# Graph layers on eight cores: a new load phase, hubs ranked in two pairs, and six output tiles added to x in output memory by DMA

## The diff under test

The first tile of x is loaded, normalized and multiplied in halves, the transposed weights are copied back one half at a time, and ScalarE runs one small function before its first work. Two of the four f32 tiles become f16 pairs. Column sums and ranking are done for samples 0 and 1, then for 2 and 3, in the same PSUM bank. The orders of work on the engines are new. For six of the eight output tiles SyncE copies x to the output by a DMA from memory to memory; the product with bias 2 is written to SBUF (four by ScalarE, two by VectorE), and GpSimd's queue issues a DMA that adds it to the output. The last two tiles are as before.

```diff
-    H_F32 = ((0, 0), (0, 1), (1, 0), (1, 1))
+    H_F32 = ((0, 0), (0, 1))
     G_F32 = ()
-    RAW = (0, 1)
-    ASIDE = (0, 1, 2, 3)
+    RAW = (0,)
+    ASIDE = ((0, 0), (0, 1), (1, 0), (1, 1), (2, 0), (2, 1), (3, 0), (3, 1))
     GROUPS = ((0, 1), (2, 3))
+
+    RANKS = ((0, 1), (2, 3))
+    ACC = ((0, 0), (0, 1), (1, 0), (1, 1), (2, 0), (2, 1))
+    assert all(len(group) == len(RANKS[0]) for group in RANKS)
+    RANK_OF = {n: z for z, group in enumerate(RANKS) for n in group}
...
-        PE_ORDER = (('bias',), ('warm', 9), ('raw',), ('bound_row',),
-                    ('weights',), ('gemm1_k0', 0, 0), ('gemm1_k0', 0, 1), ('bound_all',),
-                    ('colsum', 0), ('gemm1_k1', 0, 0), ('colsum', 1), ('gemm1_k1', 0, 1),
-                    ('colsum', 2), ('gemm1_k0', 1, 0), ('colsum', 3), ('gemm1_k1', 1, 0),
-                    ('gemm1', 1, 1), ('gemm1', 2, 0), ('hubs', 0), ('gemm1', 2, 1),
+        PE_ORDER = (('warm', 12), ('bias',), ('raw',), ('bound_row',),
+                    ('weights',), ('first',), ('colsum', 0), ('gemm1_k1', 0, 0),
+                    ('colsum', 1), ('gemm1_k1', 0, 1), ('gemm1_k0', 1, 0), ('bound_all',),
+                    ('gemm1_k1', 1, 0), ('gemm1_k0', 1, 1), ('colsum', 2), ('gemm1_k1', 1, 1),
+                    ('colsum', 3), ('gemm1', 2, 0), ('hubs', 0), ('gemm1', 2, 1),
                     ('gemm1', 3, 0), ('gemm1_k0', 3, 1), ('hubs', 1), ('gemm1_k1', 3, 1),
-                    ('gemm2', 0, 0), ('flag',), ('gemm2', 0, 1), ('gemm2', 1, 0),
+                    ('gemm2', 0, 0), ('gemm2', 0, 1), ('flag',), ('gemm2', 1, 0),
                     ('gemm2', 1, 1), ('gemm2', 2, 0), ('gemm2', 2, 1), ('gemm2', 3, 0),
                     ('gemm2', 3, 1))
...
-            sp.dma_start(x_sb[:, 0, 0], x[0, 0:P, :]).then_inc(x_in[0][0], 16)
+            sp.dma_start(x_sb[:, 0, 0, 0:HALF], x[0, 0:P, 0:HALF]).then_inc(x_half, 16)
+            sp.dma_start(x_sb[:, 0, 0, HALF:N], x[0, 0:P, HALF:N]).then_inc(x_in[0][0], 16)
             sp.dma_start(adj_sb[:, :, :], adj.rearrange("(m p) s -> p m s", p=P)).then_inc(in_adj, 16)
             for n, k in TILES[1:]:
                 sp.dma_start(x_sb[:, n, k], x[n, k * P:(k + 1) * P, :]).then_inc(x_in[n][k], 16)
 
+            for n, m in ACC:
+                sp.wait_ge(s_h[n][m], 1)
+                sp.dma_start(out[n, m * P:(m + 1) * P, :], x[n, m * P:(m + 1) * P, :]).then_inc(s_copied, 16)
             stores = 0
             for n in range(B):
                 for m in range(KT):
+                    if (n, m) in ACC:
+                        continue
...
+            if ACC:
+                sp.wait_ge(s_added, 16 * len(ACC))
...
+            def add_to_output(n, m):
+
+                pool.wait_ge(s_copied, 16 * len(ACC))
+                pool.wait_ge(s_o[n][m], 1)
+                pool.dma_start(out[n, m * P:(m + 1) * P, :], result[:, n, m], accum_op=ALU.add
+                               ).then_inc(s_added, 16)
+
             hubs = {}
             norm(0, 0)
             bound()
             norm(0, 1)
             norm(1, 0)
             norm(1, 1)
+            h_high(1, 0)
+            norm(2, 0)
             norm(2, 1)
-            norm(2, 0)
-            h_high(2, 1)
+            h_low(1, 1)
+            h_high(2, 0)
+            norm(3, 0)
             norm(3, 1)
-            norm(3, 0)
-            h_low(2, 1)
             scales()
-            h_low(2, 0)
+            hubs[0] = hub_registers(pool, 0)
             hubs[1] = hub_registers(pool, 1)
-            hubs[0] = hub_registers(pool, 0)
+            gather(pool, hubs[0], 0)
             gather(pool, hubs[1], 1)
+            h_high(3, 0)
+            h_low(3, 0)
+            hubs[3] = hub_registers(pool, 3)
             hubs[2] = hub_registers(pool, 2)
-            gather(pool, hubs[0], 0)
-            hubs[3] = hub_registers(pool, 3)
+            gather(pool, hubs[2], 2)
             gather(pool, hubs[3], 3)
-            gather(pool, hubs[2], 2)
             hub_values(0)
             set_hubs(0, hubs[0])
+            g_high(1, 0)
             hub_values(1)
-            g_high(1, 1)
             set_hubs(1, hubs[1])
+            g_high(2, 0)
             hub_values(2)
+            add_to_output(0, 0)
             set_hubs(2, hubs[2])
             hub_values(3)
+            add_to_output(0, 1)
+            add_to_output(1, 0)
+            add_to_output(1, 1)
             set_hubs(3, hubs[3])
+            add_to_output(2, 0)
+            add_to_output(2, 1)
...
+            nc.scalar.activation(preload[:, :], eps_t[:, :], ACT.Copy)
...
+            def product_back(n, m):
+
+                act.wait_ge(s_scales, 1)
+                act.wait_ge(s_bias_t, 1)
+                act.wait_ge(s_gemm2, pieces_done(n, m) + NH)
+                nc.scalar.activation(result[:, n, m], unit("gemm2", n, m)[:, :, :].rearrange("p a n -> p (a n)"),
+                                     ACT.Identity, scale=sc2[:, m:m + 1], bias=b2_t[:, m:m + 1]
+                                     ).then_inc(s_o[n][m], 1)
+
...
+            def h_half():
+
+                act.wait_ge(s_norm[0][0], 1)
+                nc.scalar.activation(h_f32[:, 0, 0, 0:HALF], x_sb[:, 0, 0, 0:HALF], ACT.Relu,
+                                     bias=nmr[:, 0, 0:1], scale=rstd[:, 0, 0:1],
+                                     accum_out=half_sum[:, 0:1]).then_inc(s_half, 1)
+
             def h_tile(n, k):
 
                 act.wait_ge(s_norm[n][k], 1)
+                if (n, k) == TILES[0]:
+
+                    nc.scalar.activation(h_f32[:, n, k, HALF:N], x_sb[:, n, k, HALF:N], ACT.Relu,
+                                         bias=nmr[:, n, k:k + 1], scale=rstd[:, n, k:k + 1],
+                                         accum_out=half_sum[:, 1:2]).then_inc(s_h[n][k], 1)
+                    return
...
-            raw_back()
+            h_half()
+            raw_back(1)
             weights_scaled()
+            raw_back(0)
             h_tile(0, 0)
             weights_high()
-            add_bias2(0, 0)
             h_tile(0, 1)
             h_tile(1, 0)
             h_tile(1, 1)
+            h_high(1, 1)
+            h_tile(2, 0)
+            set_aside(0, 0)
             h_tile(2, 1)
-            add_bias2(1, 0)
-            h_tile(2, 0)
+            h_high(2, 1)
+            colsum_back(0)
+            h_tile(3, 0)
             h_tile(3, 1)
-            h_tile(3, 0)
-            h_high(2, 0)
-            colsum_back()
-            add_bias2(0, 1)
-            add_bias2(2, 1)
-            h_high(3, 0)
-            add_bias2(1, 1)
+            set_aside(0, 1)
             h_high(3, 1)
+            set_aside(1, 0)
+            colsum_back(1)
+            set_aside(1, 1)
+            set_aside(2, 0)
+            g_tile(0, 1)
+            g_tile(1, 0)
+            g_tile(0, 0)
+            g_high(0, 0)
+            set_aside(2, 1)
+            g_tile(1, 1)
+            g_high(1, 1)
+            g_tile(2, 0)
+            set_aside(3, 1)
+            product_back(0, 0)
+            g_tile(2, 1)
+            g_tile(3, 0)
+            g_high(2, 1)
+            g_tile(3, 1)
+            add_bias2(3, 0)
+            g_high(3, 1)
+            g_high(3, 0)
+            product_back(1, 1)
+            product_back(2, 0)
             add_bias2(3, 1)
-            set_aside(2, 0)
-            g_tile(0, 0)
-            g_tile(0, 1)
-            g_high(0, 0)
-            g_high(0, 1)
-            g_tile(1, 1)
-            g_tile(1, 0)
-            g_high(1, 0)
-            set_aside(3, 0)
-            set_aside(3, 1)
-            g_tile(2, 0)
-            g_tile(2, 1)
-            g_high(2, 1)
-            g_high(2, 0)
-            g_tile(3, 1)
-            g_tile(3, 0)
-            g_high(3, 1)
-            add_bias2(2, 0)
-            add_bias2(3, 0)
+            product_back(2, 1)
...
+            def product_back(n, m):
+
+                dve.wait_ge(s_gemm2, pieces_done(n, m) + NH)
+                V.tensor_scalar(result[:, n, m], unit("gemm2", n, m)[:, :, :].rearrange("p a n -> p (a n)"),
+                                sc2[:, m:m + 1], b2_t[:, m:m + 1], ALU.mult, ALU.add).then_inc(s_o[n][m], 1)
...
+            weights_low()
+            h_low(1, 0)
+            bn_part(3, 1, 0)
+            bn_part(3, 0, 1)
             bound_largest()
             bound_power()
             bound_inverse()
-            bn_end(1, 1)
-            bn_part(2, 1, 0)
-            bn_part(2, 1, 1)
-            bn_end(2, 1)
-            bn_part(2, 0, 0)
-            bn_part(2, 0, 1)
-            bn_end(2, 0)
-            bn_part(3, 1, 0)
             bn_part(3, 1, 1)
-            bn_part(3, 0, 0)
+            bn_end(3, 0)
+            rank_quarters(0)
             bn_end(3, 1)
-            bn_part(3, 0, 1)
-            bn_end(3, 0)
-            weights_low()
+            rank_values(0)
             bound_copy()
-            set_aside(0, 0)
-            set_aside(0, 1)
-            rank_quarters()
-            rank_values()
-            rank_places()
```

(190 more changed lines are left out.)

26 lines of the change are left out of this document (15 added, 11 removed).

## The computation

```python
h = jnp.maximum(_layernorm(x, axis=-1), 0.0)           # x (32, 256, 1024); adj (256, 256) is both weights
return x + _L0_gnn_ref(h, adj, b1, adj, b2)

def _construct_adj(x, k):                              # k = 8, N = 1024 nodes
    fv = x.mean(axis=1)
    nf = fv / jnp.linalg.norm(fv, axis=1, keepdims=True)
    sim = nf[:, :, None] * nf[:, None, :]
    _, idx = jax.lax.top_k(sim, k + 1)
    idx = idx[..., 1:]                                 # in effect the same 8 "hub" nodes for every row
    adj = zeros.at[b_ix, r_ix, idx].set(1.0)
    return jnp.maximum(adj, swapaxes(adj, 1, 2)) with ones on the diagonal

def _gc(x, adj, W, b):
    return jnp.einsum('bij,bjh->bih', adj / deg, x @ W.T + b)

xr = jnp.swapaxes(x, 1, 2)
h = jax.nn.relu(_gc(xr, adj, W1, b1))
h = _gc(h, adj, W2, b2)
return jnp.swapaxes(h, 1, 2)
```

## Baseline

| | before |
|---|---|
| median of three runs | 78.83 us (78.36 to 79.16) |
| the profiled execution's own time | 78.08 us |
| its span, slowest core | 76.3 us |
| spans of the eight cores | 75.1 to 76.3 us |
| mean granted clock, by core | 0.935 to 0.975 |
| PE busy | 62.4 us (82%) |
| DVE busy | 54.1 us (71%) |
| ACT busy | 45.2 us (59%) |
| POOL busy | 32.0 us (42%) |
| HBM read, written | 4.46 MB, 4.19 MB |

### One profiled run, no edit

The page is one execution under the profiler, slowest core; times in us unless marked ns, Lnnn a source line. Parts: engine busy times, 40 slices in busy tenths (PEclk is TensorE's granted clock), DMA queues, the critical chain, the costliest instruction groups (busy, mean ns, idle before and its releaser), DMA issues.

```text
span 76.3 us, 1122 instructions; the slowest of 8 cores (75.1 to 76.3 us)
## 1 busy us (share of the span) xinstructions
PE 62.4 (82%) x294; PEld 30.7 (40%) x294; DVE 54.1 (71%) x124; ACT 45.2 (59%) x61; POOL 32.0 (42%) x133
## 2 busy tenths in 40 slices
PE   0049942899999999999719999999999999999700
PEld 0049912443334334443216334644444444444500
DVE  4618599589946423895925949479999999996700
ACT  0000069999999901999941999989999970000000
POOL 5001615727588989003597040482198810500000
PEclk9999999999999999999999569999999999999999
DMA  0899999971000000000000000000005192099852
GB/s 1 269 168 275 288 342 337 307 292 60 0 0 0 0 0 9 4 0 4 0 0 0 0 4 0 0 0 0 9 32 243 60 402 92 28 395 400 287 208 79
DMA packets 3025, 8.76 MB, mean 115 GB/s; under 512 B 324, under 2 KB 840, under 8 KB 3016
## 3 DMA queue, kind: packets, MB, share of 16 engines
q1 hardware_dynamic: 3008, 8.65, 33.6%
q10 hardware_dynamic: 8, 0.00, 0.0%
HBM read 4.46 MB, written 4.19 MB: 113 GB/s over the span
## 4 chain that ended last, share of the span: by engine, by line
PE 70%; ACT 5%; DVE 5%; DMA 4%; POOLq 4%; issue 4%; POOL 2%; ACTq 1%; DVEq 0%
PE ps_ring L1099 27%; PE ps_ring L1069 27%; PE ps_ring L1146 5%; PE ps_cs L1033 5%; DMA bias_rows<-b 4%; POOLq L299 3%; PE ps_mv L1130 2%; POOL hub_h L307 2%; DVE rank_idx L755 2%; ACT L500 2%; ACT h_f L519 2%; PE ps_ring L1023 1%; ACT w_scaled L494 1%; DVE best L742 1%; ACT w_raw L500 1%
## 5 line engine op out<-in xcount | busy, mean ns | idle before, releaser
L1099 PE MATMUL ps_ring<-g_split,w_t 128*128 128x512 f16 (+1 forms) x102 | 21.1, 367 | 0.0
L1069 PE MATMUL ps_ring<-h_f,w_raw 128*128 128x512 f32 x32 | 16.9, 670 | 0.2 <-ACT h_f L519 0.2
L1099 PEld LDWEIGHTS ps_ring<-g_split,w_t 128*128 128x128 f16 x102 | 9.9, 98 | 10.8 <-issue 0.3
L1069 PE MATMUL ps_ring<-h_split,w_t 128*128 128x512 f16 x48 | 12.5, 421 | 0.0
L828 DVE SCALAR_TENSOR_TENSOR h_f<-ps_ring,sc,x_sb 128x512 f32<-128x512 f32 (+1 forms) x17 | 11.2, 712 | 1.1 <-PE ps_ring L1099 1.0
L692 DVE BATCH_NORM_STATS2 stats<-x_sb 128x6 f32<-128x512 f32 x16 | 10.2, 671 | 2.1 <-DMA x_sb<-x 2.0
L819 DVE SCALAR_TENSOR_TENSOR g_split<-g_f,hub_g,g_split 128x1024 f16<-128x1024 f32 x8 | 10.0, 1276 | 0.0
L519 ACT ACTIVATE h_f<-x_sb,nmr,rstd 128x1024 f32<-128x1024 f32 x8 | 9.8, 1231 | 0.2 <-POOL nmr L373 0.2
L1069 PEld LDWEIGHTS ps_ring<-h_f,w_raw 128*128 128x128 f32 x32 | 6.4, 213 | 8.6 <-issue 8.6
L719 DVE COPY g_f<-ps_ring 128x1024 f32<-128x1024 f32 x5 | 6.0, 1223 | 4.5 <-PE ps_ring L1069 4.5
L531 ACT ACTIVATE x_sb<-x_sb,bias_t 128x1024 f32<-128x1024 f32 x8 | 8.9, 1134 | 0.0
(11 more groups left out here) (98 smaller groups left out, 64.7 us busy)
## 6 DMA issues: line engine op xcount, KB each, us to landing
x_sb<-x SPq DMA_DIRECT2D x8, 512.0 KB, 10.3
out<-h_f SPq DMA_DIRECT2D x6, 512.0 KB, 2.8
out<-h_f SPq DMA_DIRECT2D x3, 256.0 KB, 2.7
adj_sb<-adj SPq DMA_DIRECT2D x1, 256.0 KB, 6.2
out<-h_f SPq DMA_DIRECT2D x2, 128.0 KB, 3.1
bias_rows<-b ACTq DMA_DIRECT2D x2, 1.0 KB
```

The source lines that it names most:

```text
L1069: ins = MM(unit("gemm1", n, m)[:, hf], w[:, m * P:(m + 1) * P], src[:, hf * HALF:(hf + 1) * HALF], start=k == 0 and z == 0, stop=k == KT - ...
L1099: ins = MM(place(n, m, cols), w[:, m * P:(m + 1) * P], src[:, cols], start=z == 0, stop=z == len(terms) - 1)
```

## Measured

Slower: a run takes 11.1% more time than it did.

The changed kernel takes 87.19 us (87.08 to 87.60), where the kernel before takes 78.82: a ratio of 1.111 (95% interval 1.107 to 1.116), slower by 11%. The profiled execution took 87.08 us. Two executions of the last experiment (76.53 and 77.43 us) fell in a slower state that a program on all eight cores shows now and then, and are left out.

What follows compares the result with a forecast made beforehand. TensorE was taken to bound the kernel. Savings of 1.7 + 2.4 + 2.1 + 1.8 = 8.0 us, cut to 5.5 by layer 2's start, less 0.9 for new waits: 78.83 - 4.6 = 74.2 us, range 71.3 to 78.0.

Steps and rivals of the forecast that it cites:

- the tail of the sum: End of kernel: last accumulation issued some 4 us before layer 2 ends, landing in 5 us or so, hidden or about a microsecond.
- The strongest way to slower: Output adds: a third of 375 GB/s, 3.1 MB taking 25 us from about 54, end near 82 us; slower chance 0.10.
- The load phase: Start of kernel: first product from 14.20 to about 12.5 us by preload and halves; f16 products save another 2.4 us.
- the four replaced pairs: Load phase: four of eight f32 pairs become f16, 1.3 us instead of 1.98 each, saving 4 x 0.6 = 2.4 us.
- its gain of 1.7: Load phase: first product starting at about 12.5 us instead of 14.20, counted as 1.7 us.
- Hub products at 34 us: Hub ranking: hubs done near 34 us, where the hub products were at 39.79 before.
- The wait for the gather and the slow records behind it: Hub ranking: TensorE's 2.09 us idle and 1.8 us excess over 30 records should mostly go, first pair ranked eight microseconds earlier.
- Hubs to layer 2, and layer 2: After the hub products: 11.3 us of other engines' work, layer 2 starting near 45.5 and staying dense at 21 us.
- the 5.5: Whole kernel: about 5.5 us left of the 8.0 us sum, as layer 2 could start near 45.5 and no earlier.
- the allowance for new waits: Whole kernel: 0.9 us taken off the gain for new waits, leaving 4.6 us.

Runs made afterwards that it cites:

- the last experiment: Kernel without adding and with the bias transpose first, plus a VectorE wait for the last tile's scale before its search: 75.27 and 76.17 us, ratios 0.956 and 0.968.

## Review

### Why the prediction was wrong

The forecast was 74.2 us, 4.6 under the kernel before; the kernel took 87.19, 8.4 over it, outside the range of 71.3 to 78.0.

**Main cause: adding to output memory.** The prediction let the last accumulation (a DMA that adds the product to x in the output) land in about 5 us and cost at most a microsecond. The six adds took 12.6 us to land in the median and up to 17.4. With the same DMAs storing instead of adding, same queue, 864 packets and 3.15 MB (six output tiles then lack x), they landed in 4.1 us and the kernel took 77.34 us: the adding costs 9.9 us, of which up to 0.5 can be the difference of two chips. The packets of the adding queue took 19.8 us of all 16 DMA engines (159 GB/s), the storing ones 8.0 (394 GB/s). The adds and the stores among them filled the engines from 65 to 80 us, nine of these after the last compute engine had ended, and the last plain stores of 128 KB landed 12.7 us after issue instead of 3.1. The Trainium skill, DMA: Bandwidth & Descriptors, "Issuing engines are not separate DMA queues", says that DMAs of all issuing engines run on the same 16 DMA engines and interleave; the trace agrees, as SyncE's plain stores were delayed by GpSimd's adds.

The step that failed is the tail of the sum, the landing of the last accumulation. Its issue was forecast rightly, 4 us before layer 2 ends (66.42 and 70.48 us). Nothing in the trace before held an adding DMA, so the landing of 5 us was a guess, and a plain store was no measure for it. The strongest way to slower had the mechanism, and was given a chance of 0.10. Its sizes were off both ways: 125 GB/s and a start at 54 us, where 159 GB/s and 56.94 were measured. It put the end near 82 and the time was 87.19, as the second add was only issued at 61.27 and the DMA engines were a third busy from 55 to 60 us.

**The relief of VectorE was worth nothing.** With all outputs made and stored as before and the rest of the change kept, the kernel took 77.21 us, the same as with the storing DMAs (77.34). The prediction put no gain for it in its sum, and none came.

**The load phase.** Six f16 products took 1.46 us where a pair of f32 halves took 1.98, so the four replaced pairs gave 2.1 us of the forecast 2.4. The first product was forecast near 12.5 us and came at 14.70, later than the 14.20 of before. TensorE's order put the bias transpose behind twelve warming products, and VectorE's statistics stand behind the bias copy in its order: they started at 8.89 us. TensorE was then idle for 3.66 us, its granted clock fell to 0.50, and the first eight records took 5.23 us. With the bias transpose ahead, and no adding, the statistics started at 4.11 us, TensorE was idle for 0.68 us and kept a clock of 1.00, the first product came at 11.17, the eight records took 3.60, and the kernel took 76.25 us instead of 77.21. So the order of one small transpose, which the prediction did not weigh, made a loss of 0.5 us of its gain of 1.7.

**Hub products at 34 us.** They came at 36.52. From the first product to them lie 21.8 us, near the 21.5 that the forecast times imply, so the late first product (2.2 us after its forecast) is most of this miss of 2.5. TensorE's own work set the time: it was busy without a gap from 25 to 35 us and waited 0.37 us for the gather. The wait for the gather and the slow records behind it went about as forecast (2.09 to 0.37 us, and 8.32 to 6.63 at a clock of 1.00), though the first pair's hubs were searched 3.9 us earlier (28.12 against 32.06 us) and not eight.

Close behind runs GpSimd's chain, which the prediction left out, and it stood still: an operation of 0.19 us took 3.46 beside VectorE's search of the hubs' places and two subtractions of h. In the changed kernel this cost TensorE little. With the bias transpose ahead it did: there the first product was 4.1 us earlier than without that move (11.17 against 15.28), and the hub products only 0.6 us (36.64 against 37.20), as TensorE waited 2.64 us for what followed such an operation and the clock fell again. A VectorE wait that moved the search behind that GpSimd operation gave it 0.19 us again, and the next one took 3.56; the two times of that kernel, 75.27 and 76.17 us, leave open whether it gained.

The Trainium skill, GPSIMD Engine Reference, "Key points", says that GpSimd shares its SBUF interfaces with VectorE, with contention beside VectorE instructions that have two SBUF inputs; the subtractions are such, and the trace agrees: beside one of them alone, from 19.85 to 21.07 us in the changed kernel, an operation of 0.27 us took 1.10. A search with no subtraction behind it, at 35.75 us, slowed nothing: GpSimd's cast beside it took its usual 1.04 us. Why the operation was already held during the first search stays open.

**Hubs to layer 2, and layer 2.** The 11.2 us between them held, so the late hubs moved layer 2 to 47.69 instead of 45.5. Layer 2 took 22.8 us instead of 21: GpSimd was busy 6.2 us with issuing the adds, partly ahead of the hub columns that TensorE waited for. With storing DMAs, whose issue took it 3.5 us, layer 2 took 21.8, and with none 21.4.

**Without the adding.** Everything but the adding gave 1.15 us (78.36 to 77.21, ratio 0.986, interval 0.982 to 0.991) and not the 5.5, or 4.6 after the allowance for new waits, of the forecast. Layer 2 started 2.6 us earlier, took 0.3 longer, and the tail was 1.2 longer (4.9 against 3.7 us).

### What to carry to other kernels

Before a DMA is used for arithmetic in memory, price it in DMA engine time per byte, not in launch latency, and ask what plain stores have to queue behind it: here 512 KB cost 3.3 us of all engines added and 1.3 stored, at the end of the kernel where nothing hides it. Take work off an engine only if a wait on that engine ends the chain. When an order on one engine is changed, look at which waits of the next engine's in-order stream stand behind the moved step: one transpose moved ahead was worth 1 us. Before a start is counted as gained to the end, look for the next chain behind it: here a first product 4.1 us earlier brought the hub products forward by 0.6 us.

### What the runs showed of the hardware

- An adding DMA from SBUF to output memory moved 159 GB/s where the same one storing moved 394. The profile pages count 7.60 MB of HBM bytes read in both runs, so the read of the addend isn't in that count. Why adding takes 2.5 times a store wasn't tried.
- The issue of a 512 KB add kept GpSimd busy for 1.19 us in the mean, that of the same store for 0.59.
- A GpSimd operation on one column, 0.19 us alone, lasted 3.42 to 3.59 us on the slowest core of all six kernels with the new ranking, each time until VectorE's search and two subtractions with two SBUF inputs ended. One such subtraction alone stretched an operation of 0.27 us to 1.10; a search alone stretched nothing.
- After waits of TensorE the granted clock fell to 0.50, the lower level of 1.2 GHz: after 3.66 us of idling in the changed kernel's load phase, and after a wait of 2.45 us in the last experiment, where the next 30 records took 8.97 us instead of 6.63. In that same execution two other cores, with waits of 2.48 and 2.74 us, kept 1.00 and took 6.63, so the length of the wait alone doesn't decide.
